# Linear attention with a routed expert layer on eight cores: slots of interleaved work, DMA transposes, and an expert layer in two phases

**Profile.** How to read it: one execution, slowest core, us unless ns; L and a number is a source line. 1 busy time by engine, 2 the same in 40 slices (tenths; PEclk the granted TensorE clock), 3 DMA queues, 4 the chain that set the end, 5 groups by cost and what they waited for, 6 DMA issues and landing times.

```text
span 5168.4 us, 64943 instructions; the slowest of 8 cores (5159.5 to 5168.4 us)
## 1 busy us (share of the span) xinstructions
PE 4053.8 (78%) x24823; PEld 2259.4 (44%) x24999; DVE 1345.6 (26%) x2666; ACT 1291.5 (25%) x2339; POOL 45.6 (1%) x57
## 2 busy tenths in 40 slices
PE   4887788786666666666666662799999999999999
PEld 2333333333333333333333331455666555665555
DVE  3333323333444444444444432000000000000000
ACT  1233223222222222222222220222222222222222
POOL 0000000000000000000000003000000000000000
PEclk8877877786766766666666765899999999999999
DMA  4110111012011111111111105511111111111110
GB/s 104 33 33 17 33 33 33 17 33 33 31 48 41 41 42 61 41 41 41 61 42 41 42 33 107 94 42 41 58 42 43 44 42 41 58 42 46 42 41 33
DMA packets 123101, 231.51 MB, mean 45 GB/s; under 512 B 6554, under 2 KB 72490, under 8 KB 121780
## 3 DMA queue, kind: packets, MB, share of 16 engines
q1 hardware_dynamic: 61812, 118.12, 7.6%
q10 hardware_dynamic: 50688, 83.89, 4.3%
q0 software_dynamic: 10304, 25.33, 3.2%
HBM read 168.74 MB, written 83.89 MB: 49 GB/s over the span
## 4 chain that ended last, share of the span: by engine, by line
PE 74%; DVE 14%; issue 6%; ACT 3%; DMA 1%; ACTq 1%; another core or an unknown queue 0%; DVEq 0%; POOL 0%; SPq 0%; POOLq 0%
PE px L863 16%; PE pk L878 9%; PE pv L878 9%; PE px L747 6%; PE px L665 5%; PE pv L679 4%; PE pk L827 3%; DVE lnsum L381 3%; PE ps L765 2%; PE px L765 2%; PE pv L827 2%; PE pv L796 2%; PE ps L712 2%; DVE selw L383 2%; PE pc L712 2%
## 5 line engine op out<-in xcount | busy, mean ns | idle before, releaser
L863 PE MATMUL px<-a,selw 128*128 128x256 bf16 x8192 | 909.9, 272 | 83.9 <-DMA selw<-w,idx_s 56.6
L358 ACT ACTIVATE a<-px,b1selT 128x256 bf16<-128x256 f32 x1024 | 481.2, 473 | 1473.1 <-PE px L863 1472.2
L863 PEld LDWEIGHTS px<-a,selw 128*128 128x128 bf16 x8192 | 733.9, 97 | 258.2 <-issue 100.6
L878 PE MATMUL pv<-selw,a 128*128 128x512 bf16 x1984 | 446.0, 380 | 59.6 <-ACT a L358 32.4
L878 PE MATMUL pk<-selw,a 128*128 128x512 bf16 x2016 | 451.4, 379 | 1.7
L635 DVE SCALAR_TENSOR_TENSOR d<-pv,warena 128x512 f32<-128x512 f32 x64 | 41.2, 686 | 1480.4 <-PE pv L881 1480.4
L878 PEld LDWEIGHTS pv<-selw,a 128*128 128x128 bf16 x2048 | 195.9, 98 | 294.5 <-issue 69.0
L747 PE MATMUL px<-a,warena 128*128 128x256 bf16 x2048 | 291.5, 315 | 30.3 <-DVE a L418 30.3
L878 PEld LDWEIGHTS pk<-selw,a 128*128 128x128 bf16 x2048 | 194.9, 98 | 241.2 <-issue 14.5
L679 PE MATMUL pv<-warena,a 128*128 128x512 bf16 x1007 | 230.4, 379 | 75.0 <-DVE a L443 74.1
L765 PE MATMUL ps<-a,wqf_s 64*128 64x256 bf16 x512 | 152.8, 400 | 164.9 <-DVE selw L517 158.6
(11 more groups left out here) (138 smaller groups left out, 3585.3 us busy)
## 6 DMA issues: line engine op xcount, KB each, us to landing
selw<-x SPq DMA_DIRECT2D x16, 2048.0 KB, 9.6
selw<-x SPq DMA_DIRECT2D x32, 1024.0 KB, 7.7
x1scr<-selw ACTq DMA_DIRECT2D x32, 1024.0 KB, 8.4
warena<-x1scr SPq DMA_DIRECT2D x32, 1024.0 KB, 8.2
out<-d ACTq DMA_DIRECT2D x32, 1024.0 KB, 8.8
ytscr<-d ACTq DMA_DIRECT2D x32, 512.0 KB, 5.7
a<-ytscr SPq DMA_DIRECT2D x32, 512.0 KB, 4.1
warena<-wk POOLq DMA_DIRECT2D x1, 2048.0 KB, 30.9
```

The costliest lines, as they stand in the source:

```text
L358: act.activation(h_C[:, fc, :], PX[:, (fc % 2) * 512:(fc % 2) * 512 + 256], AF.Relu, bias=b1selT[:, fc:fc + 1], scale=1.0).then_inc(s_hev, 1)
L863: i_f = pe.matmul(PX[:, (fc % 2) * 512:(fc % 2) * 512 + 256], w1v[:, dc, fc * 128:(fc + 1) * 128], yv[:, dc, :], start=(dc == 0), stop=(dc ...
L878: pe.matmul(pb, h_C[:, fc, st * 128:(st + 1) * 128], w2v[:, fc, half * 512:(half + 1) * 512], start=(fc == 0), stop=False)
```

**Old kernel.**

| | before |
|---|---|
| median of 3 runs, us | 5169.25 |
| fastest run, us | 5168.92 |
| span of the profiled execution, us | 5168.4 |
| TensorE matmul busy, us (share) | 4053.8 (78%) |
| VectorE busy, us (share) | 1345.6 (26%) |
| ScalarE busy, us (share) | 1291.5 (25%) |
| granted TensorE clock, mean | 0.816 |
| DMA, MB moved | 231.51 |

**Computes.**

```python
# per sequence: x (8192, 1024); H, DH, F = 16, 64, 256
def attn(x, ...):                      # x is layer-normed
    q = (x @ Wq + bq).reshape(b, n, H, DH)        # k, v alike
    q_prime = exp(einsum('bnhd,df->bnhf', q, wq_feat))
    k_prime = exp(einsum('bnhd,df->bnhf', k, wk_feat))
    k_sum = k_prime.sum(axis=1)
    D_inv = 1.0 / (einsum('bnhf,bhf->bnh', q_prime, k_sum) + 1e-06)
    context = einsum('bnhf,bnhd->bhfd', k_prime, v)
    out = einsum('bnhf,bhfd,bnh->bnhd', q_prime, context, D_inv)
    return out.reshape(b, n, H * DH) @ Wproj + bproj
def ffn(x, ...):                       # 8 experts, one per sequence
    top1 = argmax(einsum('bh,he->be', x.mean(axis=1), Wr) + br)
    h = relu(x @ W1[top1] + b1[top1])  # 1024 -> 4096
    return h @ W2[top1] + b2[top1]     # 4096 -> 1024
x = x + attn(layernorm(x))
x = x + ffn(layernorm(x))
```

**Change tried.** The program is rewritten. A slot handles one pair of heads of one group of 512 tokens; 128 slots do keys and values, 128 do queries. In a slot TensorE interleaves the features of this pair, a unit of the K or Q projection for eight slots later, the context or numerator matmuls of the slot before, and a unit of the V projection or of the output projection of an earlier group (12 slots behind). The feature weights become a block-diagonal 128x512 matrix, so that a head pair is one matmul on all 128 rows. The context is computed features-first, so that no transposes of it are needed. All transposes of tokens (x, attention, second layer norm) become DMA transposes on SyncE's queue; the transposed x is stored and loaded again for the queries. Layer norm uses bn_stats. Biases are added by VectorE and GpSimd, column sums by VectorE. The expert layer runs W1 over the whole sequence in tiles of 1,024 tokens, stores the hidden layer (64 MB) in HBM, and then runs W2 over tiles of 512 tokens that are loaded back. Loads go through GpSimd's queue, and weights are laid out on the host for long rows. The core of the diff:

```diff
 D = 1024
 H = 16
-FD = 256
 DFF = 4096
 NEXP = 8
-TG_A = 512
-TG_B = 256
-TG_C = 256
-NA = SEQ // TG_A
-NB = SEQ // TG_B
-NCT = SEQ // TG_C
+TG = 512
+NG = SEQ // TG
+NS = 8
+TF = 1024
+NT1 = SEQ // TF
+NT2 = SEQ // TG
+LAG = 12
 
...
+        def att(t):
+            sp.wait_ge(s_cev, QS + 8 * (t + 1))
             if t >= 2:
+                sp.wait_ge(s_pmm, 8 * (t - 1))
+            for s in range(4):
+                sp.dma_start_transpose(out=attT[t % 2][:, :, s * 128:(s + 1) * 128],
+                                       in_=atok[t % 2][:, s, :]
+                                       ).then_inc(s_att[4 * (t % 2) + s], 16)
...
+        def exps(q):
+            for i in range(2):
+                act.wait_ge(s_feat, 2 * q + i + 1)
+                if i == 0 and q >= 3:
+                    act.wait_ge(s_cmm, q - 2)
+                act.activation(kp[q % 3][:, i * 1024:(i + 1) * 1024], FP[i][:, :], AF.Exp
+                               ).then_inc(s_exp, 1)
...
+        def kev(u):
+            g, c = u // 8, u % 8
+            act.wait_ge(s_kmm, u + 1)
+            b = bkc if u < QS else bqc
+            act.activation(kT[g % 2][:, c, :], (VP if 0 < u < 8 and u % 2 else KQ)[:, :], AF.Identity,
+                           bias=b[:, c:c + 1], scale=1.0).then_inc(s_kev, 1)
...
+        def quot(q):
+            t, p = (q - QS) // 8, q % 8
+            dve.wait_ge(s_cmm, q + 1)
+            n4 = NN[:, :].rearrange("p (b n) -> p b n", b=2)[:, :, 0:260].rearrange(
+                "p b (k f) -> p b k f", f=65)
+            c = mark(dve.tensor_scalar(den[:, :].rearrange("p (b k) -> p b k", b=2), n4[:, :, :, 64],
+                                       1e-6, None, ALU.add))
+            dve.wait_ge(s_d, c)
+            c = mark(dve.reciprocal(rec[:, :], den[:, :]))
+            dve.wait_ge(s_d, c)
+            if p == 0 and t >= 2:
+                for s in range(4):
+                    dve.wait_ge(s_att[4 * (t % 2) + s], 16 * (t // 2))
+            for b in range(2):
+                i_q = dve.tensor_tensor(
+                    atok[t % 2][:, 2 * b:2 * b + 2, p * 128:(p + 1) * 128].rearrange(
+                        "p s (h f) -> p s h f", f=64),
+                    n4[:, b, :, 0:64].rearrange("p (s h) f -> p s h f", s=2),
+                    rec[:, 4 * b:4 * b + 4].rearrange("p (s h) -> p s h", s=2)
+                    .to_broadcast([128, 2, 2, 64]), ALU.mult)
+            i_q.then_inc(s_cev, 1)
...
+        def x1add(w):
+            m, hf = w // 2, w % 2
+            dve.wait_ge(s_pmm, w + 1)
+            if hf == 0:
+                dve.wait_ge(s_xb, m + 1)
+            xt = xs[m % 8][:, hf * 512:(hf + 1) * 512]
+            dve.scalar_tensor_tensor(xt, VP[:, :], 1.0, xt, ALU.mult, ALU.add).then_inc(s_x1, 1)
+            if hf == 1:
+                dve.wait_ge(s_x1, w + 1)
+                c = stat2(xs[m % 8], m % 4)
+                dve.wait_ge(s_d, c)
+                if m >= 4:
+                    dve.wait_ge(s_yn, m - 3)
+                dve.bn_aggr(mv[1][:, m % 4, :], st6[:, m % 4, :]).then_inc(s_yst6, 1)
...
+    def pe_prog(pe):
...
+        def vunit(u, s, hf):
+            g = u // 8
+            if u == 0:
+                pe.wait_ge(s_kev, 8)
+            else:
+                pe.wait_ge(s_vev, u)
+            if g == 0:
+                pe.wait_ge(s_wv[hf], 16)
+            for dc in range(8):
+                i_v = pe.matmul(VP[:, :], xT[g % 3][:, dc, s * 128:(s + 1) * 128], wv[:, hf, dc, :],
+                                start=(dc == 0), stop=(dc == 7))
+            i_v.then_inc(s_vmm, 1)
+
+        def kfeat(q):
+            t, p = q // 8, q % 8
+            pe.wait_ge(s_kev, q + 1)
+            for i in range(2):
+                if q >= 1:
+                    pe.wait_ge(s_exp, 2 * (q - 1) + i + 1)
+                for s in (2 * i, 2 * i + 1):
+                    i_f = pe.matmul(FP[i][:, (s % 2) * 512:(s % 2 + 1) * 512],
+                                    kT[t % 2][:, p, s * 128:(s + 1) * 128], wkf[:, :],
+                                    start=True, stop=True)
+                i_f.then_inc(s_feat, 1)
+
+        def qfeat(q):
+            t, p = q // 8, q % 8
+            pe.wait_ge(s_kev, q + 1)
+            for fh in range(2):
+                pe.wait_ge(s_exp, 2 * (q - 1) + fh + 1)
+                for hh in range(2):
+                    i_f = pe.matmul(FP[fh][:, hh * 512:(hh + 1) * 512],
+                                    wqf[:, hh * 256 + fh * 128:hh * 256 + (fh + 1) * 128],
+                                    kT[t % 2][:, p, :], start=True, stop=True)
+                i_f.then_inc(s_feat, 1)
+
+        def ctxmm(q):
+            t, p = q // 8, q % 8
+            pe.wait_ge(s_exp, 2 * q + 2)
+            if p == 0:
+                pe.wait_ge(s_vev, 8 * (t + 1))
+            if q >= 2:
+                pe.wait_ge(s_cev, q - 1)
+            for hh in range(2):
+                for fh in range(2):
+                    for s in range(4):
+                        a = s * 512 + hh * 256 + fh * 128
+                        o = (q % 2) * 512 + (hh * 2 + fh) * 65
+                        i_c = pe.matmul(NN[:, o:o + 65], kp[q % 3][:, a:a + 128],
+                                        va[t % 2][:, s, 2 * p + hh, :],
+                                        start=(hh == 0 and fh == 0 and s == 0), stop=(s == 3),
+                                        skip_group_check=True)
+            i_c.then_inc(s_cmm, 1)
+
+        def nummm(q):
+            p = q % 8
+            pe.wait_ge(s_exp, 2 * q + 2)
+            pe.wait_ge(s_cev, q)
             for s in range(4):
+                for hh in range(2):
+                    o = (s // 2) * 512 + ((s % 2) * 2 + hh) * 65
+                    for fh in range(2):
+                        a = fh * 1024 + hh * 512 + s * 128
+                        b = ((2 * p + hh) * 2 + fh) * 65
+                        i_c = pe.matmul(NN[:, o:o + 65], kp[q % 3][:, a:a + 128], ctxT[:, b:b + 65],
+                                        start=(s % 2 == 0 and hh == 0 and fh == 0), stop=(fh == 1),
+                                        skip_group_check=True)
+            i_c.then_inc(s_cmm, 1)
+
+        def proj(w):
+            g, s, hf = w // 8, (w % 8) // 2, w % 2
+            if w == 0:
+                pe.wait_ge(s_wp, 16)
+                pe.wait_ge(s_vev, QS)
             else:
+                pe.wait_ge(s_x1, w)
+            if hf == 0:
+                pe.wait_ge(s_att[4 * (g % 2) + s], 16 * (g // 2 + 1))
+            for dc in range(8):
+                i_p = pe.matmul(VP[:, :], attT[g % 2][:, dc, s * 128:(s + 1) * 128],
+                                wp[:, dc, hf * 512:(hf + 1) * 512],
+                                start=(dc == 0), stop=(dc == 7))
+            i_p.then_inc(s_pmm, 1)
...
+        for q in range(QS):
+            kfeat(q)
+            kunit(q + 8)
+            if q >= 1:
+                ctxmm(q - 1)
+            if q + 8 < QS:
+                vunit(q + 8, (q % 8) // 2, q % 2)
+        for q in range(QS, NSL + LAG):
+            if q < NSL:
+                qfeat(q)
+            if q + 8 < NSL:
+                kunit(q + 8)
+            if q == QS:
+                ctxmm(q - 1)
+            elif q <= NSL:
+                nummm(q - 1)
+            if q - QS - LAG >= 0:
+                proj(q - QS - LAG)
...
+        for t in range(NT1):
+            pe.wait_ge(s_yld[t % 2], 16 * (t // 2 + 1))
+            for fc in range(32):
+                n = 32 * t + fc
+                if t == 0 and (fc < 4 or fc % 4 == 0):
+                    pe.wait_ge(s_w1[fc if fc < 4 else 3 + fc // 4], 16)
+                if n >= 2:
+                    pe.wait_ge(s_relu, n - 1)
+                for hf in range(2):
+                    for dc in range(8):
+                        i_f = pe.matmul(FP[n % 2][:, hf * 512:(hf + 1) * 512], w1[:, fc, dc, :],
+                                        yT[t % 2][:, dc, hf * TG:(hf + 1) * TG],
+                                        start=(dc == 0), stop=(dc == 7))
+                i_f.then_inc(s_f1, 1)
+        pe.wait_ge(s_relu, 32 * NT1)
+        for j in range(NT2):
+            pe.wait_ge(s_hld[j % 2], 16 * (j // 2 + 1))
             for s in range(4):
+                m = 4 * j + s
+                for hf in range(2):
+                    if m >= 2:
+                        pe.wait_ge(s_oc, 2 * (m - 2) + hf + 1)
+                    bk = FP[hf][:, (m % 2) * 512:(m % 2 + 1) * 512]
                     for fc in range(32):
+                        if j == 0 and s == 0 and hf == 0 and fc % 4 == 0:
+                            pe.wait_ge(s_w2[fc // 4], 16)
+                        i_o = pe.matmul(bk, hb[j % 2][:, fc, s * 128:(s + 1) * 128],
+                                        w2[fc // 8][:, fc % 8, hf * 512:(hf + 1) * 512],
+                                        start=(fc == 0), stop=(fc == 31))
+                    i_o.then_inc(s_f2, 1)
...
+    def twice(w):
```

(244 more changed lines are left out.)

1160 lines of the change are left out of this document (364 added, 796 removed).

**Forecast.** TensorE was taken to bound the kernel: 2,955 us of 512-column matmuls, 377 of 65-column ones, and 60, 20, 60 and 15 us added make 3,487. Predicted 3,490 us, 3,390 to 3,800 in 8 of 10 cases.

**Effect.** The kernel now needs 33.9% less time.

The rewritten kernel took 3,416 and 3,417 us where the one before took 5,169: the ratio is 0.661, with a 95% interval of 0.659 to 0.663.

The account below looks back on a forecast made before the run.

Parts of the forecast that it names:

- TensorE bounds the kernel, and gaps and clock both cost: Old kernel: TensorE busy 965 of 1,000 us in experts, 726 of 900 in keys, 802 of 1,200 in queries, clock 0.69.
- If a slot keeps TensorE busy, the clock stays near 1.00: New attention slots: interleaved work keeps the clock near 1.00, as in the expert stage; 0.85 would add about 260 us.
- The 512-column matmuls: Attention (5,120) and experts (8,192): 13,312 matmuls at 0.222 us each, 2,955 us.
- The 65-column matmuls: 4,096 matmuls of 65 columns at an estimated 0.092 us each at full clock, 377 us.
- The waits: Added: start 60 us, keys to queries 20, last tiles, router and first gathered weights 60, end 15.
- The DMA transposes could hold the query stage: 128 transposes of 128x1024 on one queue; at 20 us each the query stage alone would last 2,560 us.

**Why the prediction was right.**

The main cause of the 34% is that TensorE stands less and runs at a higher clock. In the old kernel it stood in attention for 950 of 3,160 us, often for 5 us and more, and ran at a mean clock of 0.72 of 2.4 GHz; in the new one it stood for 289 of 1,577 us, at 0.93. By estimate idle time gave 661 and the clock 529 of the 1,754 us, less work 393 and the expert layer the remaining 171.

Runs show a good half of it. With the same work in a serial order inside a slot the new kernel took 4,180 us in place of 3,416, so that order is worth 764 us. The old kernel, with nothing but its key stage's layer norm cut into pieces, did that stage in 989 us in place of 1,216, of which 158 us were the same matmuls at a higher clock; as a whole it took 4,997 in place of 5,169. Less work is the smaller part as far as it was put back: with the old number of transposes and extra columns as matmuls of no use the new kernel took 3,545, some 130 more. What isn't isolated: the new kernel with the serial slot is still 989 us faster than the old one, with 868 us of idle time in attention and a clock of 0.88. The larger part of that is TensorE's shorter busy time, and no run divides it among shorter waits, other forms of matmuls and fewer columns.

- "TensorE bounds the kernel, and gaps and clock both cost": right. The split given above, by busy time and clock, is an estimate, good to about 100 us; of the part for less work only about 130 us were shown by putting work back. The prediction put the query stage's gaps down to VectorE, with waits of 145 and 105 us. The largest one it left out, 163 us for ScalarE's exponential, up to 11.2 us at a time. At 2,006 us the timeline has ScalarE standing behind VectorE's layer norm ahead of such an exponential, so there the reading holds:

```profile
PE pv L796 <- ACT a L333: 163.2, 37, 11.2
...
2006.09 0.29 ACT L282 ACTIVATE lnvar<-lnvar,epscol 128x2 f32<-128x2 f32 x1 [9.87 <-DVE lnvar L398]
```

- "If a slot keeps TensorE busy, the clock stays near 1.00": right for the key stage (0.99), not for the query stage (0.90). There TensorE waited 14 times about 10 us for the transposed x, which GpSimd loaded behind its other work. With that load issued earlier the wait fell from 133 to 7 us, the clock rose to 0.97, and the kernel took 3,307 us. Most of this gain is idle time; the higher clock itself gave 21 to 27 us.
- The 512-column matmuls, 2,955 us in the sum: about 76 too high. The experts' 8,192 took 1,766 us, 0.216 each; in attention 1,288 less 175 is 1,113 us.
- The 65-column matmuls, 377 us in the sum: they measured 91.5 + 83.2 = 175 us. This is the step that failed most. The price came from a kernel that issued them in fours, two to a bank, at the lower clock: busy time divided by the count (0.27 us for two) counts the time in which the last one runs out, and not only the distance to the next. Sixteen in a row start about 0.03 us apart.
- The waits, 155 us in the sum (60 at the start, 20 between keys and queries, 60 before the experts, 15 at the end): TensorE idled 360 us. The wait for the transposed x is the 133 us that were not foreseen: the load's place in GpSimd's order, behind stores and additions that wait for later results, stands in the new kernel, and this was not followed through.
- So 3,487 against 3,416 is close partly by luck: two errors of about 200 us, on the 65-column matmuls and on the waits, stand against each other, and what is left is the 76 us of the 512-column ones.
- "The DMA transposes could hold the query stage" (at 20 us each, an end at about 5,300 us): they did not. They landed in 2.8 to 4.8 us by the medians, and TensorE's waits name them for 70.8 us, of which 64 is the kernel's start.
- The change of the feature matmuls to the full array, with zero blocks, gives nothing by itself: with each head on its 64 rows the kernel took 3,380 to 3,404 us, not more.
- The expert layer in two phases gave 171 us, 93 of them idle time; no run took it alone.

**What to carry to other kernels.**

Look for the long waits of TensorE before counting its matmuls: in these runs waits of 6 to 10 us cost their own time and then the clock of the work behind them, for some 4 us in the new query stage and some 30 in the old key stage, while waits of 2 us in the slots of the serial key stage cost only themselves. A block of work on another engine that TensorE must wait out, such as a layer norm of a whole tile, is cut into pieces between the small steps that TensorE needs; a load is put in its queue ahead of anything that waits for a later result. A price for small matmuls is taken from rows where as many follow each other as in the new code.

**What the runs showed of the hardware that was not expected.**

- The clock did not follow the busy share. With a wait of about 2 us in each slot TensorE was busy 144 of 200 us and had 0.99; the old key stage, busy 726 of 900 us with waits of up to 6.8 us, had 0.77.
- The clock can stay down long after a wait. In the old key stage it stayed at 0.50 for some 30 us behind a wait of 6.2 us, with TensorE busy 24.26 of 25 us on matmuls of 64 rows or 65 columns; in the new query stage, with 128x512 matmuls next, it was back some 4 us behind a wait of 10 us. No run separates the kind of matmul from the rest.
- Two heads' features on 64 rows each, written to different PSUM banks, ran at the same time: 0.23 us for what takes 0.43 us on all rows with zero blocks. The Trainium skill says that tiles of the array operate independently and can run matmuls in parallel (TensorEngine Tiling (Array Packing), Key Properties); the timeline agrees.
- Matmuls of 65 columns with a fresh 128x128 weight each start about 0.03 us apart when sixteen follow each other: 0.49 us from the first to the start of the next group.
